# The first attention's start: constants on GpSimd moved ahead, the norm ahead of the key projection, idle products on TensorE, and an earlier turn of the first maxima

**Profile.** The page is one execution under the profiler, slowest core; times in us unless marked ns, Lnnn a source line. Parts: engine busy times, 40 slices in busy tenths (PEclk is TensorE's granted clock), DMA queues, the critical chain, the costliest instruction groups (busy, mean ns, idle before and its releaser), DMA issues.

```text
span 703.6 us, 16634 instructions; the slowest of 8 cores (690.4 to 703.6 us)
## 1 busy us (share of the span) xinstructions
PE 615.9 (88%) x7006; PEld 419.9 (60%) x7006; DVE 398.3 (57%) x771; ACT 319.7 (45%) x966; POOL 79.8 (11%) x116
## 2 busy tenths in 40 slices
PE   4569899999999889998979999799978859998777
PEld 2226566344554566766647776667965537776546
DVE  2578753554533477675578879544154654432744
ACT  2226574322322777765387786422213623432451
POOL 0611110000001001001000101010006003310110
PEclk9759999999978999999999999989986989997999
DMA  7688702400200200000200000060031050004000
GB/s 195 152 195 219 252 3 94 146 1 0 102 0 6 56 2 2 2 2 2 58 3 3 2 1 3 2 200 41 1 112 36 0 139 3 4 4 180 1 1 4
DMA packets 34937, 39.22 MB, mean 56 GB/s; under 512 B 14256, under 2 KB 32560, under 8 KB 33968
## 3 DMA queue, kind: packets, MB, share of 16 engines
q1 hardware_dynamic: 34864, 38.17, 18.9%
HBM read 31.28 MB, written 4.78 MB: 51 GB/s over the span
## 4 chain that ended last, share of the span: by engine, by line
PE 71%; DVE 14%; ACT 6%; issue 5%; DMA 3%; POOL 2%; SPq 0%; DVEq 0%; ACTq 0%; POOLq 0%
PE ps L1346 6%; PE ps L1375 5%; PE ps L1146 4%; PE ps L1386 4%; PE ps L1330 4%; PE ps L1158 4%; PE ps L1147 4%; PE ps L798 2%; PE ps L2032 2%; PE ps L1676 2%; PE ps L312 2%; PE ps L1357 2%; DVE arena L1466 2%; PE ps L379 2%; PE ps L336 2%
## 5 line engine op out<-in xcount | busy, mean ns | idle before, releaser
L1448 DVE TENSOR_REDUCE negmax<-ps 128x4 f32<-128x1024 f32 (+1 forms) x64 | 69.5, 1087 | 44.5 <-PE ps L1346 44.2
L1422 ACT ACTIVATE prob<-ps,negmax 128x256 f32<-128x256 f32 (+1 forms) x176 | 76.9, 460 | 24.0 <-DVE negmax L1448 23.9
L1175 ACT ACTIVATE prob<-ps 128x512 f32<-128x512 f32 (+1 forms) x36 | 19.8, 549 | 70.8 <-PE ps L1110 44.6
L1185 DVE TENSOR_TENSOR prob<-prob,ps 128x512 f32<-128x512 f32 (+1 forms) x36 | 22.6, 628 | 49.6 <-ACT prob L1175 49.5
L857 DVE TENSOR_REDUCE km<-ps 128x2 f32<-128x512 f32 x64 | 41.2, 685 | 10.5 <-PE ps L758 9.1
L1493 POOL COPY probT<-rsum 128x1024 f32<-128x1024 f32 x16 | 16.6, 1041 | 202.8 <-DVE rsum L1480 202.8
L1422 ACT ACTIVATE km<-ps,negmax 128x256 f32<-128x256 f32 (+1 forms) x80 | 35.0, 463 | 10.2 <-DVE negmax L1448 10.1
L1422 ACT ACTIVATION_READ_ACCUMULATOR prob<-ps,negmax 128x1 f32 x176 | 38.3, 218 | 0.0
L1158 PE MATMUL ps<-prob,mA 128*128 128x512 f32 (+1 forms) x88 | 35.5, 501 | 3.1 <-DVE prob L1190 2.4
L1146 PE MATMUL ps<-hT,mA 128*128 128x512 f32 (+1 forms) x88 | 37.0, 503 | 1.0 <-DVE km L1086 0.6
L379 PE MATMUL ps<-identb 128*128 128x512 bf16 x120 | 37.5, 433 | 0.0
(11 more groups left out here) (374 smaller groups left out, 1289.3 us busy)
## 6 DMA issues: line engine op xcount, KB each, us to landing
arena<-in_e SPq DMA_DIRECT2D x2, 4096.0 KB, 15.7
arena<-qkscratch SPq DMA_DIRECT2D x16, 256.0 KB, 5.2
qkscratch<-arena SPq DMA_DIRECT2D x16, 192.0 KB, 5.5
mA<-in_m SPq DMA_DIRECT2D x1, 3072.0 KB, 9.9
w<-in_w SPq DMA_DIRECT2D x1, 2240.0 KB, 19.8
mA<-v_all SPq DMA_DIRECT2D x32, 64.0 KB, 2.1
w<-in_relv SPq DMA_DIRECT2D x1, 2048.0 KB, 9.6
mA<-in_m SPq DMA_DIRECT2D x1, 1920.0 KB, 13.4
```

What stands on the lines that cost most here:

```text
L1422: last = nc.scalar.activation(A.probs(u)[:, nk * i:nk * i + nk], ps[:, 2 * (u % 2) + p, :].rearrange("p (s k) -> p s k", s=2)[:, s, 0:nk], ...
L1448: nc.vector.tensor_reduce(negmax[:, u % 2, :], s, X, ALU.max, negate=True).then_inc(A.maxed.sem, 1)
```

**Starting point.**

- median of 3 runs: 704.5 us
- the profiled execution's own time: 705.58 us
- its span (slowest core, 7): 703.6 us
- spans of all cores: 690.4 to 703.6 us
- TensorE busy, weight loads: 615.9 us (88%), 419.9 us (60%)
- VectorE, ScalarE, GpSimd busy: 398.3 (57%), 319.7 (45%), 79.8 us (11%)
- granted TensorE clock, mean of core 7: 0.942
- granted clock, 6.00 to 14.00 / 18.00 to 22.00 / 22.00 to 30.00 us: 1.00 / 0.69 / 1.00
- granted clock, 30.00 to 34.00 / 34.00 to 50.00 us: 0.59 / 0.50

**Task.**

```python
def _layernorm(x, axis=-1, eps=1e-05):
    m = jnp.mean(x, axis=axis, keepdims=True)
    v = jnp.var(x, axis=axis, keepdims=True)
    return (x - m) / jnp.sqrt(v + eps)
...
    def _L0_xattn_ref(query, key, value, Wq, bq, Wk, bk, Wv, bv, Wo, bo):
        ...
        q = proj(query, Wq, bq)
        k = proj(key, Wk, bk)
        v = proj(value, Wv, bv)
        cos, sin = rope_tables(S, Hd)
        ...
    x = x + jnp.tanh(g_xattn[0]) * _L0_xattn_ref(_layernorm(x, axis=-1), ctx_1024, ctx_1024, L0_xattn_Wq, L0_xattn_bq, L0_xattn_Wk, L0_xattn_bk, L0_xattn_Wv, L0_xattn_bv, L0_xattn_Wo, L0_xattn_bo)
    x = x + jnp.tanh(g_ffn[0]) * _L0_ffn_ref(_layernorm(x, axis=-1), L0_ffn_gate_w, L0_ffn_we_gate, L0_ffn_we_up, L0_ffn_we_down, L0_ffn_ws_gate, L0_ffn_ws_up, L0_ffn_ws_down)
```

**Modification.** GpSimd writes its own constants first, then `identb` and the head marks; only the four casts of loaded tables stay behind the keys' parts. TensorE does 11 idle products (`glow`) before the norm and 2 more after each of its first two steps, and the keys of the first half are projected after the norm instead of inside it. VectorE finishes the norm before the keys' rotary products. In the attention TensorE waits for all of `made` only before the first `a0_less_max`, does two idle products (`heat(5, 2)`) in each of the six leading steps, and turns the first group's maxima at step -2 instead of -1.

```diff
--- before.py
+++ after.py
@@ -231,6 +231,7 @@
         x_done = sem("x_done")
         made = sem("made")
         heads_marked = sem("heads_marked")
+        lit = sem("lit")
         gated = sem("gated")
         chain = sem("chain")
         links = [0]
@@ -379,6 +380,12 @@
                 nc.tensor.matmul(ps[:, bank, :].rearrange("p (k n) -> p k n", n=P), identb[:, :],
                                  identb[:, :].unsqueeze(1).broadcast_to([P, 4, P]), start=True, stop=True)
 
+        def glow(n):
+
+            for _ in range(n):
+                nc.tensor.matmul(ps[:, 7, :].rearrange("p (k n) -> p k n", n=P), onesb[:, :],
+                                 onesb[:, :].unsqueeze(1).broadcast_to([P, 4, P]), start=True, stop=True)
+
         def heated_norm_pe(pe, k, src, wait_src, bank, times=1, has_mean=True):
             n = Norm(k, src, has_mean)
             norm_center(pe, n, wait_src)
@@ -665,27 +672,28 @@
 
         def l0_attn_pool(pool):
             tt = nc.gpsimd.tensor_tensor
+            nc.gpsimd.memset(onesb[:, :], 1.0).then_inc(lit, 1)
+            nc.gpsimd.memset(ones[:, :], 1.0)
+            nc.gpsimd.memset(zerob[:, :], 0.0)
+            nc.gpsimd.memset(cparts_wide[:, :, :], 0.0)
+            nc.gpsimd.memset(up2_flat[:, E2 * HID2:], 0.0)
+            nc.gpsimd.memset(v9[:, :, :, HD:HD + 1], 1.0)
+            nc.gpsimd.memset(max_rows[:, :, :], 0.0)
+
+            pool.wait_ge(heads_marked, 2)
+            nc.gpsimd.tensor_copy(identb[:, :], ident[:, :])
+            marks = [max_rest[:, g, :].unsqueeze(2).broadcast_to([P, 8, P]) for g in range(2)]
+            nc.gpsimd.tensor_tensor(head_of, marks[0], marks[1], ALU.add).then_inc(made, 1)
             for i in range(2):
                 rope_sum(pool, tt, i, 1)
                 part_rest(pool, tt, i, 1)
                 part_last(pool, tt, i, 1)
 
             pool.wait_ge(ld["t"], 16 * len(loads["t"]))
-            nc.gpsimd.memset(ones[:, :], 1.0)
-            nc.gpsimd.memset(onesb[:, :], 1.0)
-            nc.gpsimd.memset(zerob[:, :], 0.0)
-            nc.gpsimd.memset(cparts_wide[:, :, :], 0.0)
-            nc.gpsimd.memset(up2_flat[:, E2 * HID2:], 0.0)
-            nc.gpsimd.tensor_copy(identb[:, :], ident[:, :])
             nc.gpsimd.tensor_copy(iota_e[:, :], iota[:, 0:E1])
             nc.gpsimd.tensor_copy(beforeb[:, :], before[:, :])
             nc.gpsimd.tensor_copy(qmaskb[:, :], qmask)
             nc.gpsimd.tensor_copy(causalb[:, :], causal[:, :]).then_inc(made, 1)
-            pool.wait_ge(heads_marked, 2)
-            nc.gpsimd.memset(v9[:, :, :, HD:HD + 1], 1.0)
-            nc.gpsimd.memset(max_rows[:, :, :], 0.0)
-            marks = [max_rest[:, g, :].unsqueeze(2).broadcast_to([P, 8, P]) for g in range(2)]
-            nc.gpsimd.tensor_tensor(head_of, marks[0], marks[1], ALU.add).then_inc(made, 1)
 
         def part_sp(sp):
 
@@ -826,18 +834,26 @@
                 mm = nc.tensor.matmul(ps[:, 6 + G % 2, 0:P], w0[:, 5 + m, :], onorm[:, tile(m)], start=(m == 0), stop=(m == 3))
             mm.then_inc(a0["outed"], 1)
 
+
+        FIRST_TURNS = {-2: 0, **{4 * G - 1: G for G in range(1, GROUPS)}}
+
         def a0_pe(pe):
             clear_outputs(pe)
-            pe.wait_ge(made, 3)
             for n in range(-AHEAD, PAIRS + 5):
+                if n == 0:
+
+                    pe.wait_ge(made, 3)
+                    a0_less_max(pe, n)
                 if n + AHEAD < PAIRS:
                     a0_score(pe, n + AHEAD)
-                if 0 <= n < PAIRS:
+                if n < 0:
+                    heat(5, 2)
+                if 0 < n < PAIRS:
                     a0_less_max(pe, n)
                 if 2 <= n < PAIRS + 2:
                     a0_weigh(pe, n - 2)
-                if n % 4 == 3 and -1 <= n < PAIRS - 1:
-                    a0_turn_maxima(pe, (n + 1) // 4)
+                if n in FIRST_TURNS:
+                    a0_turn_maxima(pe, FIRST_TURNS[n])
                 if n > PAIRS + 1:
                     heat(0, 3)
                 if n >= 6 and n % 4 == 2:
@@ -861,8 +877,8 @@
             for n in range(-AHEAD, PAIRS + 4):
                 if n + AHEAD < PAIRS:
                     maxima(n + AHEAD)
-                if n % 4 == 3 and -1 <= n < PAIRS - 1:
-                    G = (n + 1) // 4
+                if n in FIRST_TURNS:
+                    G = FIRST_TURNS[n]
                     v.wait_ge(a0["turned"], G + 1)
                     v.wait_ge(made, 3)
                     for g in range(2):
@@ -937,7 +953,15 @@
                     l0_project(pe, i, 1)
                 return project
 
-            norm_pe(pe, 0, xT, x_ready(0), after_center=keys(0))
+            pe.wait_ge(lit, 1)
+            glow(11)
+            n = Norm(0, xT)
+            norm_center(pe, n, x_ready(0))
+            glow(2)
+            norm_vary(pe, n)
+            glow(2)
+            norm_widen(pe, n)
+            keys(0)(pe)
             norm_ready(0)(pe, 0)
             l0_project(pe, 0, 0)
             keys(1)(pe)
@@ -973,11 +997,9 @@
                 nc.vector.tensor_reduce(max_rest[:, g, :], ident[:, 64 * g:64 * g + 24].rearrange("p (h k) -> p h k", k=3), X,
                                         ALU.add).then_inc(heads_marked, 1)
 
-            def first_keys(v):
-                v.wait_ge(ld["c2"], 16)
-                rope_products(v, 0, 1)
-
-            norm_dve(v, 0, xT, hT, None, after_copies=first_keys)
+            norm_dve(v, 0, xT, hT, None)
+            v.wait_ge(ld["c2"], 16)
+            rope_products(v, 0, 1)
             tt = nc.vector.tensor_tensor
             rope_products(v, 0, 0)
             rope_sum(v, tt, 0, 0)
```

**Effect.** Faster: a run takes 0.95% less time than it did.

The changed kernel takes 698.53 us (median of 15 runs, 694.55 to 701.76) against 704.16 us for the kernel before, measured beside it (median of 15, 700.33 to 708.44). The ratio is 0.9905, with a 95% interval of 0.9886 to 0.9925: 5.3 to 8.0 us less of 704.16.

A forecast was written before the change was run, and what follows sets the result against it. It took the first 53 us as bound by a chain of waits through constants' landing, GpSimd's sums, cuts, constants and head marks. 3.7 + 0.5 + 2 = 6.2 us, transfers perhaps keeping 1, gave 698.8 us, between 695.8 and 702.2.

The forecast's parts named there:

- The sum of the forecast: First 53 us: 3.7 from the scores' start, 0.5 from the turn, 2 from the clock, together 6.2 us.
- Nothing the norm gains can be kept until the second part of the constants lands: Start of the kernel: VectorE's key products start when the constants land at 14.4 us, in either kernel.
- The last cut of the queries' first half and GpSimd's second round end about 2.6 us earlier: Ahead of the scores: the cut ends near 22.6 instead of 25.2 us, GpSimd's second round near 27.5 instead of 30.1.
- GpSimd's 5.2 us of constants leave the path, and the first scores start 3.7 us earlier: Between 30.1 and 35.3 us: constants fit before 14 us; first scores start at about 31.7 instead of 35.35.
- The turn one step earlier gives 0.5 us: First scores to first score less its maximum: the maxima's copy passes ahead of one pair of reductions, 0.5 us.
- The idle products in the leading steps give 2 us by the clock: First four pairs: full clock from the first group on, 6.0 us instead of 8.0.
- The transfers may keep 1 us, and nothing behind is tied to a fixed time: Transfers may hold back 1 us of the 6.2; behind the first 53 us nothing is tied to a fixed time.

The follow-up runs named there:

- the norm part alone: Kernel before with only the norm ahead of the keys and the idle products around it: attention ended at 114.55 us, median span 692.6 us against 697.0.
- the attention part alone: Kernel before plus two idle products in each of six leading steps and first maxima turned at step -2: attention ended at 112.7 us, median span 691.4.

**Why the prediction was right in its time and wrong in steps of its sum.**

The time was forecast at 698.8 us and measured at 698.53, a ratio of 0.9905 (0.9886 to 0.9925). The main cause: layer 0's attention ends 4.75 us earlier (the start of the last product of its last output projection at 107.55 us instead of 112.3, medians of 8 cores), because its scores start 1.7 us earlier behind VectorE's first rotary product (20.65 to 18.95 us) and the way from the first scores to the first output projection is 2.0 us shorter (25.15 to 23.15) at the full clock; 1.35 us more come off the rest of the attention (53.65 to 52.3). The medians of the parts add up to 5.05 us. The sum of the forecast, 6.2 us with up to 1 us kept back, came out by luck in part: it had the start of the scores 2 us too large and 0.5 us for the turn that did not last, and it lacked the 1.35 us of the rest.

- **Nothing the norm gains can be kept until the second part of the constants lands.** It held for the finished kernel: VectorE's first rotary product starts at 13.5 us before and 13.45 after. But it holds only thanks to the idle products, which the forecast gave no price. Without them around the norm that product started at 16.75 us and the first scores at 37.05 instead of 32.4: on one core centering took 3.75 us, against 1.96 on a core with them.
- **The last cut of the queries' first half and GpSimd's second round end about 2.6 us earlier.** It held on the slowest core (25.16 to 22.26 and 30.1 to 27.2 us). Over all cores both gained 1.25 us (the cut 9.3 to 8.05 behind the first rotary product), since on cores 0 to 3 of the kernel before the queries' projection already had the full clock, 1.98 or 1.99 us for its row of four against 3.06 to 3.63 on cores 4 to 7.
- **GpSimd's 5.2 us of constants leave the path, and the first scores start 3.7 us earlier.** This step failed. The start moved by 2.35 us between the slowest cores and by 1.7 us over all. The constants hid a wait that ended with them: the parts of queries and keys come back from memory. On the slowest core of the kernel before, the last of the four transfers, issued at 29.15 us, took 5.9 us and landed at 35.03, and GpSimd's marks ended at 35.31:

```profile
L704 SPq DMA_DIRECT2D arena<-qkscratch x2: 573/596/620, 28.5 to 29.1; - x2
...
DMA to landing us min/median/max: 5.3/5.6/5.9
```

Three of 8 cores waited for the landing already in the kernel before, all 8 after, and on the other five the marks ended at most 0.4 us behind it. The forecast put these transfers 2.5 to 3.5 us earlier and still entered 3.7. The first scores follow that cut of the queries through memory and back: they start 10.9 us after its start before and 11.0 after (medians of 8 cores), so they can move little further than the cut does. With GpSimd's constants alone moved ahead, the start did not move (20.65 us, the landing last on all cores, in a trace whose cut came 0.5 us later); with them put back behind the parts in the changed kernel, where the scores don't wait for them, it did not move either (18.95 us). With only the norm ahead of the keys and its idle products, and the scores still waiting for the constants, it moved all the way (19.05 us). How that divides between the order and the idle products no run separates; on cores 0 to 3, where the queries' projection had the full clock before, the start gained 1.15 us, on the others 2.0. With the first batch's transfers kept apart from the writes behind them the start came at 18.7 us, within the 0.5 us by which two traces of the changed kernel differ.
- **The turn one step earlier gives 0.5 us.** It showed at the first score less its maximum (9.4 to 8.4 us behind the first scores, without idle products in the leading steps; it needs the new order at step 0 as well, where the first score less its maximum is taken ahead of the next scores, since the turn without it left 9.4 and the order without the turn 9.5) and was gone at the first output projection (24.95 us against 25.15).
- **The idle products in the leading steps give 2 us by the clock.** It held: 2.0 us with them and the turn added to the kernel before (23.15 us), and nearly all lost when they alone were taken out of the changed kernel (24.95). From 40 to 50 us the granted clock of a core is 1.00 with them and 0.53 without, with TensorE busy for 8.25 and 8.22 us. These two levels are the ones that the Trainium skill gives, in "TensorE: Matmul & The Clock Gate", Part 1 on the clock gate (2.4 GHz when it has been busy, 1.2 GHz when it has been idle); the trace agrees, as the clock stood at 0.50 while TensorE waited from 26 to 30 us and rose between 34 and 40 us, in which it was busy for 4.94 of 6 us.
- **The transfers may keep 1 us, and nothing behind is tied to a fixed time.** The median span of the cores fell by 4.5 us, so the gain was kept to the end. What the forecast did not have is the last stretch, from the first output projection to the last. It is 51.15 to 51.6 us in the six traces without a fall of the clock on most cores, plus TensorE's idle time without a wait: 2.05 us before and 0.95 changed (1.25 in a second trace of it), a difference of 1.1 us out of the 1.35. With the norm part alone and with the attention part alone it was 55.6 us, idle for 2.65 and 2.85 us, and on 5 of 8 cores the granted clock fell between 60 and 84 us (0.87 to 0.96 on the mean).

That idle time falls at the ends of TensorE's instruction blocks. All 123 such gaps of ten traces between 45 and 108 us end 186 to 189 above a multiple of 256 in the count of TensorE's instructions, and at each of the 76 over 0.7 us the next product started 0.86 to 1.64 us after a packet of 16,384 bytes had ended on the queue of the instructions. The Trainium skill, in "Runtime: NRT & Kernel Launch", Instruction fetch mechanics, says that each engine's sequencer fetches its instructions in blocks of 16 KiB, 256 instructions, by a DMA queue of its own, and that crossing from one block to the next is mostly hidden. The traces agree with the block and the queue, and from 90 to 108 us with the hiding; where transfers were dense (a share of 0.83 or more) TensorE stood at some of these places, for up to 3.2 us. The 27 idle products and their 27 weight loads move the ends of the blocks against the work: with none of these 54 instructions the idle time was 1.45 and 2.05 us, with 24 or 30 of them 2.5 to 3.25, with all 0.95 to 1.65. That this is why the last stretch got shorter stays open, as no run changed the number of instructions alone, and so does why the packets come late.

**What to carry to other kernels.**

When several waits end within a microsecond of each other, taking away the one that the profile names gives only the distance to the next: look up when each transfer landed, and on every core, not on the slowest alone. Here that distance was 0.28 us on the slowest core, and 5.2 us of work were taken off for it. Idle products in TensorE's waiting time decided the clock of the work behind them (2.0 us from the first scores to the first output projection), so when products are moved out of a gap, ask what keeps the clock up there in their place. And a gain at one mark need not reach the next: the norm part alone saved 1.6 us and the attention part alone 2.0 us at their own marks, and in the one trace of each the attention ended no earlier than in the kernel before (114.55 and 112.7 us against 112.3), with more idle time at the ends of the instruction blocks and a fallen clock. Over the whole kernel these two traces were no slower, with median spans of 692.6 and 691.4 us against 697.0, so a mark and a whole time have to be read together.

**What the hardware showed beyond that.**

- The granted clock in the records reads 1.00 from the start of the run, also over the first 19 us of core 4 of the kernel without idle products at the norm, where the products took about twice their time until past 18 us (3.75 against 1.96 us). Early in a run the duration of a known product tells the speed, and not the column.
- From 45 to 108 us TensorE's idle time without a wait stood only where a stretch of 256 instructions ends, up to 3.2 us at a time, most often near the counts 1,211 and 1,467 whatever the kernel did there, and over 0.7 us only where transfers were dense (a share of 0.83 or more over the 3 us before). Added instructions move these places against the work.
- A gap of 2.97 us with no wait was followed by a granted clock of 0.67, 0.50 and 0.56 over the next 4 us, and 1.00 after that. The length of the gap alone doesn't decide it: one of 2.9 us on core 6 of the kernel with the attention part alone left the clock at 1.00.
- The time from the issue of the transfers that bring the first batch's parts back to the first scores hardly changes, 8.15 to 8.75 us in the medians of ten traces, whatever was moved around it.
